# A three-layer transformer block on eight cores: transposes ahead of matmuls, weights after the first tile of x, a third row buffer

## The edit

The first weight and scale loads are issued after the first x tile has landed. A third bf16 row buffer (`xnb2`) is placed over the memory of the bias tile; rows of the head rotate over three buffers, the first bias load waits until all 32 rows of the head are transposed, and the adds of the first bias move from before pass 0's loads into them. TensorE transposes all four rows of a tile before any matmul of the head (at the last tile some matmuls of tile 6 stand between). GpSimd prepares seven of the first nine slabs instead of three, the first of them before it issues loads 4 to 8; VectorE prepares the other two after the first tile's scales; `READY` takes slabs up later.

```diff
-POOL_PREP = (3, 5, 7)
-READY = (4, 6, 8, 9, 9, 9, 9, 9)
+POOL_PREP = (2, 3, 4, 5, 6, 7, 8)
+READY = (2, 3, 5, 7, 9, 9, 9, 9)
...
     buf = ring + [U[1]]
+    st3 = ExitStack()
+    xnb2 = st3.enter_context(nc.sbuf_tensor("xnb2", [128, 1024], BF16))
+    st3.close()
     bias = E(nc.sbuf_tensor("bias", [128, 512], F32))
...
+    xnbuf = xnb + [xnb2]
...
+    def row_buf(ln, n):
+        N = 16 * ln + n
+        return xnbuf[N % 3] if ln < 2 else xnb[N % 2]
...
@@ sync_prog
             if p:
                 s.wait_ge(gBias, pass_end(p - 1))
+            else:
+                s.wait_ge(tTr, 32)
             s.dma_start(out=bias[:], ...)
@@ act_prog, apply
-            if N >= 2:
+            if ln < 2 and N >= 3:
+                a.wait_ge(tTr, N - 2)
+            if ln >= 2:
                 a.wait_ge(tTr, N - 1)
...
-            a.activation(xnb[N % 2][:], ...)
+            a.activation(row_buf(ln, n)[:], ...)
@@ pool_prog
+        g.wait_ge(sX[0][3], 16)
         load_sz(0, 0)
         for s in range(4):
             load(s)
-        g.wait_ge(sX[0][3], 16)
+        prep(2)
         for s in range(4, HEAD):
             load(s)
-        for s in POOL_PREP:
+        for s in range(3, HEAD):
             prep(s)
-        for i in range(8):
-            add_bias(0, i)
         for p, (layer, og, tiles) in enumerate(PASSES):
...
-                if p and 4 <= j < 4 + len(tiles):
+                if 4 <= j < 4 + len(tiles):
                     add_bias(p, j - 4)
@@ pe_prog
         for t in range(8):
             ln, n = t // 4, 4 * (t % 4)
             transposes(ln, n)
+            transposes(ln, n + 1)
+            if t == 7:
+                for s in range(3):
+                    head(s, 6)
+            transposes(ln, n + 2)
+            if t == 7:
+                for s in range(3, HEAD):
+                    head(s, 6)
+            transposes(ln, n + 3)
 
             if t:
                 for s in range(READY[t - 1], READY[t]):
                     for u in range(t):
                         head(s, u)
-            transposes(ln, n + 1)
-            if t < 6:
-                for s in range(min(4, READY[t])):
+            if t != 6:
+                for s in range(READY[t]):
                     head(s, t)
-                transposes(ln, n + 2)
-                for s in range(4, min(8, READY[t])):
-                    head(s, t)
-                transposes(ln, n + 3)
-                for s in range(8, READY[t]):
-                    head(s, t)
-            elif t == 6:
...
@@ dve_prog, apply
-            v.wait_ge(tTr, 4 * t + k - 1)
-            v.tensor_scalar(xnb[k % 2][:], ...)
+            if 4 * t + k >= 3:
+                v.wait_ge(tTr, 4 * t + k - 2)
+            v.tensor_scalar(row_buf(ln, n)[:], ...)
@@ dve_prog
         v.memset(epsc[:], EPS).then_inc(vEps, 1)
-        prep(0)
-        prep(1)
         for t in range(8):
             for c in range(8):
                 x_stats(t, c)
                 if t and c in (3, 5):
                     apply(t - 1, 2 + c // 4)
             aggregate(t // 4, (t,))
-            if t < 4:
-                prep((2, 4, 6, 8)[t])
             scales(t // 4, (t,))
+            if t == 0:
+                prep(0)
+                prep(1)
```

More of the change, by code:

```diff
@@ L268, in apply @@
                 a.wait_ge(vRed, 64)
-            a.activation(xnb[N % 2][:], res(t, 1024 * k, 1024), AF.Identity,
+            a.activation(row_buf(ln, n)[:], res(t, 1024 * k, 1024), AF.Identity,
                          bias=nmi[:, t:t + 1], scale=istd[:, t:t + 1]).then_inc(aApp, 1)
@@ L393, in transposes @@
                 ins = t_.transpose(psT[:, 1024 * b + 128 * m:1024 * b + 128 * (m + 1)],
-                                   xnb[N % 2][:, 128 * m:128 * (m + 1)], idn_sb[:])
+                                   row_buf(ln, n)[:, 128 * m:128 * (m + 1)], idn_sb[:])
             ins.then_inc(tTr, 1)
@@ L555, in apply @@
             v.wait_ge(vNmi, t + 1)
-            v.wait_ge(tTr, 4 * t + k - 1)
-            v.tensor_scalar(xnb[k % 2][:], res(t, 1024 * k, 1024), mv[:, 2 * t:2 * t + 1],
+            if 4 * t + k >= 3:
+                v.wait_ge(tTr, 4 * t + k - 2)
+            v.tensor_scalar(row_buf(ln, n)[:], res(t, 1024 * k, 1024), mv[:, 2 * t:2 * t + 1],
                             istd[:, t:t + 1], ALU.subtract, ALU.mult).then_inc(vApp, 1)
```

## The program it belongs to

```python
def ffn(x, qweight, scales, scaled_zeros, bias):
    w = qweight.astype(jnp.float32) * scales + scaled_zeros
    return jnp.einsum('bsi,oi->bso', x, w.reshape(O, I)) + bias

def attn(data, mask, weight, bias):
    bm = mask.reshape(Nb, BH, Kb, BW).sum(axis=(1, 3)) > 0      # 32 x 32 blocks
    wb = weight.reshape(Nb, BH, Kb, BW) * bm[:, None, :, None]
    return jnp.einsum('bsk,nk->bsn', data, wb.reshape(N, K)) + bias

x = x + 0.5 * ffn(layernorm(x), qweight, scales, scaled_zeros, ffn_bias)
x = x + attn(layernorm(x), mask, weight, attn_bias)
x = x + 0.5 * ffn(layernorm(x), qweight, scales, scaled_zeros, ffn_bias)
```

## Where the time went without the edit

| what | value |
|---|---|
| time, median of 3 runs | 1506.42 us (1505.56 to 1507.62) |
| the profiled execution's own time | 1505.79 us |
| its span, slowest core (core 5) | 1504.2 us |
| spans of the 8 cores | 1490.6 to 1504.2 us |
| TensorE matmul busy, whole span | 1404.4 us (93%) |
| TensorE matmul busy, 40 to 120 us | 54.5 of 80 us |
| granted TensorE clock, 60 to 140 us, in four stretches | 0.91, 0.83, 0.83, 0.83 |
| VectorE busy / ScalarE busy / GpSimd busy | 986.3 / 162.7 / 543.1 us |

### Its profile

The page is one execution under the profiler, slowest core; times in us unless marked ns, Lnnn a source line. Parts: engine busy times, 40 slices in busy tenths (PEclk is TensorE's granted clock), DMA queues, the critical chain, the costliest instruction groups (busy, mean ns, idle before and its releaser), DMA issues.

```text
span 1504.2 us, 20334 instructions; the slowest of 8 cores (1490.6 to 1504.2 us)
## 1 busy us (share of the span) xinstructions
PE 1404.4 (93%) x6912; PEld 653.6 (43%) x6912; DVE 986.3 (66%) x1276; ACT 162.7 (11%) x158; POOL 543.1 (36%) x684
## 2 busy tenths in 40 slices
PE   1678999999999888999999999988899999999998
PEld 0333444444444344444444444444444444444443
DVE  5755778987987976635535445567886656656763
ACT  2560000000000157000000000026500000000000
POOL 4122433433433433342342342443344324424422
PEclk9879999999999999999999999999999999999999
DMA  9704344545554458855555655694452443443442
GB/s 281 244 2 118 91 127 140 154 147 145 152 147 136 126 99 119 123 78 82 84 82 79 85 84 78 100 134 111 139 157 76 148 147 91 134 147 101 120 137 77
DMA packets 95428, 181.33 MB, mean 121 GB/s; under 512 B 10720, under 2 KB 11872, under 8 KB 95328
## 3 DMA queue, kind: packets, MB, share of 16 engines
q0 software_dynamic: 66816, 121.66, 38.8%
q1 hardware_dynamic: 14688, 33.20, 7.6%
q10 hardware_dynamic: 13824, 25.17, 5.3%
HBM read 171.47 MB, written 16.91 MB: 125 GB/s over the span
## 4 chain that ended last, share of the span: by engine, by line
PE 83%; DVE 6%; issue 5%; DMA 3%; ACT 2%; DVEq 0%; POOL 0%; ACTq 0%; POOLq 0%
PE ps L402 81%; DVE ring L503 3%; PE psT L393 3%; DMA ring<-ql 2%; ACT xnb L269 1%; DMA ring<-wl 1%; DVE stats L523 1%; DVE R L517 1%; DVE R L515 0%; DVE ring L506 0%; DVE xnT L563 0%; ACT xnT L275 0%; DVE mv L538 0%; ACT std L257 0%; DVE xnb L557 0%
## 5 line engine op out<-in xcount | busy, mean ns | idle before, releaser
L402 PE MATMUL ps<-ring,xnT 128*128 128x512 bf16 x6128 | 1356.9, 383 | 13.6 <-DVE ring L506 7.3
L402 PEld LDWEIGHTS ps<-ring,xnT 128*128 128x128 bf16 x6128 | 601.0, 99 | 738.0 <-issue 44.2
L324 POOL DMA_DIRECT2D ring<-ql x287 | 157.0, 548 | 552.8 <-PE ps L402 514.3
L503 DVE TENSOR_TENSOR ring<-ring,U 128x1024 bf16<-128x1024 bf16 x284 | 232.2, 818 | 143.2 <-DMA ring<-ql 135.9
L506 DVE TENSOR_TENSOR ring<-ring,U 128x1024 bf16<-128x1024 bf16 x284 | 290.7, 1024 | 30.3 <-DVE ring L503 0.9
L497 DVE TENSOR_TENSOR ring<-ring,U 128x1024 bf16<-128x1024 bf16 x160 | 164.7, 1037 | 168.7 <-DMA ring<-wl 168.5
L348 POOL TENSOR_TENSOR R<-R,bias 128x512 f32<-128x512 f32 x192 | 250.8, 1308 | 35.4 <-DVE xnb L557 27.5
L324 POOL DMA_DIRECT2D ring<-wl x160 | 87.1, 544 | 309.5 <-PE ps L402 307.2
L393 PE MATMUL psT<-idn_sb,xnb 128*128 128x128 bf16 x768 | 64.7, 235 | 81.2 <-ACT xnb L269 73.8
L517 DVE SCALAR_TENSOR_TENSOR R<-ps,R 128x512 f32<-128x512 f32 x128 | 78.6, 683 | 79.4 <-PE ps L402 79.3
L523 DVE BATCH_NORM_STATS2 stats<-R 128x6 f32<-128x512 f32 x192 | 127.5, 684 | 0.0
(11 more groups left out here) (17 smaller groups left out, 32.6 us busy)
## 6 DMA issues: line engine op xcount, KB each, us to landing
ring<-ql POOLq DMA_DIRECT2D x287, 256.0 KB, 2.7
ring<-wl POOLq DMA_DIRECT2D x160, 256.0 KB, 4.5
R<-x_in SPq DMA_DIRECT2D x32, 512.0 KB, 21.8
mb<-mask ACTq DMA_DIRECT2D x64, 256.0 KB, 3.1
y<-R SPq DMA_DIRECT2D x32, 256.0 KB, 2.6
y<-R ACTq DMA_DIRECT2D x32, 256.0 KB, 3.1
bias<-fb SPq DMA_DIRECT2D x18, 256.0 KB, 4.7
U<-szl POOLq DMA_DIRECT2D x16, 256.0 KB, 4.3
```

The costliest lines, as they stand in the source:

```text
L324: g.dma_start(out=buf[SLOT[s]][:], in_=src[16 * og + s % 16]).then_inc(sW[SLOT[s]], 16)
L402: ins = t_.matmul(ps[:, 512 * t:512 * (t + 1)], xnT[:, D * t + 128 * kt:D * t + 128 * (kt + 1)], buf[SLOT[s]][:, 512 * kk:512 * (kk + 1)], ...
L503: v.tensor_tensor(w3, w3, bass.AP(U[og % 2], 0, [[1024, 128], [0, 2], [1, 512]]), ALU.mult).then_inc(vMul, 1)
```

## A guess before measuring

The prediction took TensorE's back-to-back matmuls to bound the kernel after about 121 us, with the change acting before. It summed 3 + 20 - 8 = 15 us off the steady matmuls' start and the end: 1491.5 us, range 1484 to 1501.

## Timing with the edit

About level: a run takes 0.18% more time than it did.

Over 17 runs of each, the changed kernel took 1509.72 us (median) against 1507.62 us; the ratio of the paired runs is 1.0018, with a 95% interval of 1.0011 to 1.0025: slower by 2.7 us, where 15 us off were forecast. Some executions of any kernel are slowed on part of the cores; the medians from here on leave out all runs above 1515 us (1509.67 after, 1506.73 before), while the ratios of the experiments still count a few runs of the kernel before at 1522 to 1525 us, which makes some of their intervals wide. The profiled execution took 1511.13 us with a span of 1509.6 us (core 0; 1494.9 to 1509.6 us over the cores).

A forecast was written before the change was run, and what follows sets the result against it.

The forecast's parts named there:

- some 30 us of slack: Near the head's end: the bias load's new wait and its moved adds were said to have this much room.
- Transposes ahead: First eight tiles: removes the deviation's 3.3 us wait per step, leaving near 7.7 us; up to 20 us over six steps.
- the catch-up: Fourth and fifth tiles: late slabs cost 26 and 34 matmuls, 6 and 8 us, more at low clock; 8 us subtracted.
- Weights after the first tile: At the start: first scales near 20 instead of 28.03 us; VectorE then waits for weights, so 3 of 8 us stay.
- The way to the other side: In the head: slabs 4 to 8 come later, TensorE catches up at half clock, all given back: 1512 us; slower 0.06.
- What follows only shifts: After the steady matmuls start: the 15 us won there also come off the end.

## Looking back

### Why the prediction was wrong

**The main cause.** The prediction put the steady matmuls 15 us earlier; they started 4.2 us later. Of these 19.2 us, 7.0 us are a longer wait behind the head, for its next (tenth) slab, and 12.2 us are gains of the head that did not come: 8.0 us in the stretch from the second to the eighth tile, 2.3 us at the first and 1.9 us at the last tile. The longer wait is what turned a gain into a loss, and the step that failed there is one that the prediction dismissed in a sentence: that the new wait of the bias load, and its moved adds, had some 30 us of slack. For the adds' result, which is needed only at the end of the first pass, the slack did no harm: with the adds later still the kernel was faster.

But the load and the adds were moved onto the moment in which TensorE has run out of slabs and waits for the tenth. There the slab's load took 8.18 instead of 4.67 us, and its two preparation steps on VectorE 3.54 and 1.58 instead of 0.70 us each, on the slowest cores of the two profiles; over the cores, the time from that load to the first matmul grew by 7.0 us. With only the bias load and the adds moved to behind the tenth slab's preparation, the steady matmuls started 8.4 us earlier, and the kernel took 0.9961 of the time before (0.9944 to 0.9978) instead of 1.0018: 5.9 us faster instead of 2.7 us slower. With the adds alone moved, the preparation was back at 0.69 us a step and the steady matmuls started 6.9 of these 8.4 us earlier (4.5 of 8.6 us by the ratios, whose interval is wide); moving the load brought the rest.

The kernel before had a bias load near the head's end too, that of the second pass, but 4.5 us ahead of the slab's load (core 5) and not 2.3 us, and with no adds behind it.

**Transposes ahead: the right wait, half the size.** The prediction said that a tile's deviation waits 3.3 us for the copy of a row that stands behind the matmuls, and that taking this away gives up to 20 us over six steps; it took 8 us off for slabs that are caught up late, which left 12. With the new order alone in the kernel before, so without later slabs, the stretch from the second tile's scales to the eighth's fell from 64.8 to 54.3 us, by 10.5 us and not 20, and the kernel took 0.9933 of the time (0.9917 to 0.9950), 10.1 us less. That this is near 12 is luck. One of the six steps had no such wait: on core 5 before, the eighth tile's scales follow those of 94.62 us by 7.97 us:

```profile
102.59 0.16 DVE L549 SCALAR_TENSOR_TENSOR nmi<-mv,istd 128x1 f32<-128x1 f32 x1
```

And the other five fell to between 8.5 and 10.2 us, not to 7.7, since VectorE still prepares slabs in two of them and in the long ones waits for transposes behind the matmuls of the tile before. TensorE's granted clock over the stretch was 0.75 to 0.85 on the cores before and 0.86 to 1.00 with the new order alone; how much of the 10.5 us it brought was not tried.

**Seven slabs on GpSimd: mis-sized.** In the whole change that stretch fell only to 60.8 us, by 4.0 us instead of 12. The prediction counted the catch-up as 26 and 34 matmuls, but not that VectorE's steps slow down beside GpSimd's, though the profile before had this already. On core 5 a multiply of the preparation took 0.69 us alone and 2.54 us beside GpSimd's:

```profile
13.30 0.69 DVE L503 TENSOR_TENSOR ring<-ring,U 128x1024 bf16<-128x1024 bf16 x1 [12.10 <-DMA ring<-ql]
...
22.67 2.11 POOL L331 TENSOR_TENSOR ring<-ring,U 128x1024 bf16<-128x1024 bf16 x1 [2.79 <-DMA ring<-ql]
22.79 2.54 DVE L503 TENSOR_TENSOR ring<-ring,U 128x1024 bf16<-128x1024 bf16 x1
```

Added to the kernel that has only the new order, the seven slabs with their later taking up made the same stretch 10.7 us longer (65.0 us): VectorE was busy for 3.7 us more, though it had two preparations less, and waited some 7 us more, on core 4 once 3.65 us for a transpose behind 34 matmuls. The tenth slab's load was issued 6.1 us later, at a cost of 3.9 us by the ratios and 5.5 us by the medians. The move to GpSimd and the later taking up were not parted by a run.

**Weights after the first tile: a gain that does not stay.** Forecast were 8 us earlier first scales, of which 3 us stay at the second tile. The first scales came 10.8 us earlier (15.6 against 26.4 us), and at the second tile 0.7 us was left (38.5 against 39.2 us): VectorE works in order, and on core 0 stood 9.0 us for slabs issued from 14.30 us on, of which the first was there 10.5 us later. Added to the kernel that has only the new order, this part brought the second scales 4.7 us later and the steady matmuls 6.3 us later; its cost is 4.9 us by the medians, while the ratio leaves it open (interval 0.9897 to 0.9983). With these loads put back to the start in the changed kernel, the steady matmuls started 4.4 us sooner and the time was level with that before (medians 1504.9 and 1505.1 us). These two parts, the third buffer and the moved adds together make the head 6.1 us later than the transposes alone do, so the two parts' costs do not add.

**The way to the other side.** The prediction named late weights and a catch-up at half clock, with 1512 us. The time was near that, but by another way, which is luck: the head ended 2.8 us earlier than before, and the loss came behind it; the fifth tile's catch-up, at 80 to 88 us on core 0, ran at a granted clock of 1.00.

**What follows only shifts: right.** From the first steady matmul to the end, the slowest cores took 1382.8 us before and 1382.1 us after.

What a third buffer is worth by itself was not tried. Here it lay on the memory of the bias tile, and that is what tied the bias load to the end of the head.

### What to carry to other kernels

When a buffer is laid over another tile, the load of that tile moves to the end of the buffer's life; ask what else starts at that moment, not only when the tile is needed. Slack is counted twice: up to the consumer of the moved work, and for the work that it now runs beside. When work is moved from VectorE to GpSimd, count also what VectorE's other steps lose while GpSimd runs, and try the parts of a change one by one: here the order of TensorE alone won 10.1 us, and the parts beside it gave all of it back.

### What the runs showed of the hardware

Steps of VectorE with two inputs in SBUF, and the normalising of a row, were held up while GpSimd worked. After the change, core 0:

```profile
46.85 2.12 POOL L348 TENSOR_TENSOR ring<-ring,U 128x1024 bf16<-128x1024 bf16 x1
...
47.54 1.44 DVE L550 SCALAR_TENSOR_TENSOR nmi<-mv,istd 128x1 f32<-128x1 f32 x1
48.91 2.46 DVE L524 BATCH_NORM_STATS2 stats<-R 128x6 f32<-128x512 f32 x4
48.92 2.13 POOL L345 TENSOR_TENSOR ring<-ring,U 128x1024 bf16<-128x1024 bf16 x1
...
51.20 2.12 POOL L348 TENSOR_TENSOR ring<-ring,U 128x1024 bf16<-128x1024 bf16 x1
51.29 2.58 DVE L559 TENSOR_SCALAR xnb<-R,mv,istd 128x1024 bf16<-128x1024 f32 x1
```

A step on one element of each partition took 1.44 instead of 0.16 us and ended at 48.98 us, when GpSimd's ended (46.85 + 2.12 = 48.97). The normalising of a row took 2.58 instead of 0.80 us and ended 0.55 us after GpSimd's step (53.87 against 53.32 us); so did the multiply at 22.79 us in the kernel before (25.33 against 24.78 us). The statistics, with one input, took their 2.46 us for four as ever, beside GpSimd's next step. The Trainium skill, page "SBUF — State Buffer", section "Who interferes with whom", says that only the port pair that VectorE and GpSimd share causes contention, that it is an exclusive lock, and that a VectorE instruction with two SBUF inputs contends with a GpSimd instruction that reads SBUF; the trace agrees, with 48.98 against 48.97 us.

The bias load was dear for its size on some cores. The DMA view of core 0 after the change, from 111 to 118 us, gives for each queue the packets, MB and the time that they took as a share of 16 engines:

```profile
q1 hardware_dynamic: 144, 0.26, 44.1%
q10 hardware_dynamic: 141, 0.27, 16.1%
```

The load of one bias row into all 128 partitions (q1) held the engines 2.7 times as long as the mask loads (q10) for as many bytes. It is not always so: over 10 us from just ahead of that load, its queue took 1.0 to 3.1 us of all 16 engines over the eight cores, and 0.8 to 1.9 us in the kernel before, where it is the second pass's load. But of the seven cores on which the slab took over 7.5 us to come, in the changed kernel and in that with the adds alone moved, six have 2.3 us or more here, and none of the others has. That the load is why the slab beside it was late fits the kernel with the bias load moved too; why it is slow on some cores and not on others was not tried.
